# Flamingo block, attention phase: the value bias added by VectorE instead of TensorE, with VectorE, ScalarE, TensorE and GpSimd taking their work in another order

## The chip, the cores and the metric

The kernel runs on one core of one Trainium2 chip. The core has TensorE (PE in the profile), VectorE (DVE), ScalarE (ACT), GpSimd (POOL) and SyncE (SP, which only issues transfers). Each runs its own program in its own order; an instruction that needs another engine's result waits on a semaphore, and everything behind it on that engine waits with it. The metric is the device time of one execution in microseconds (us); lower is better. Matrix products can only be written to PSUM, and GpSimd can't read PSUM.

## The reference

```python
x = x + tanh(g_xattn) * xattn(layernorm(x), ctx, ctx, mask)      # x: 32 x 112 x 256, ctx: 32 x 375 x 256
x = x + tanh(g_ffn)   * ffn(layernorm(x))

def xattn(q, k, v, mask):                                        # per batch
    qp = relu(q @ Wq + bias_q); kp = relu(k @ Wk + bias_k); vp = relu(v @ Wv + bias_v)
    logits = relu(qp @ kp.T) / 16 + mask
    return relu(logits @ vp)                                     # no softmax here

def ffn(hs):
    # 16 heads of 8 (self attention with softmax over 112 positions), output product,
    # router: softmax over 8 experts, the best 2, then per expert gelu(. @ w1 + b1) @ w2 + b2
    return hs + 0.3 * moe_out
```

The change touches `vp = relu(v @ Wv + bias_v)`: the bias of the values and its relu.

## The kernel before

The kernel has two phases. In the first, a software pipeline runs over 32 batches. Iteration `i` works on five batches at once: `live(-1)` loads and normalises batch i+1, `live(0)` does the cross attention of batch i, `live(1)` the self attention's projections of batch i-1, `live(2)` its scores, softmax and weighted sum, `live(3)` the router, `live(4)` the placing of rows for the experts and their scatter to memory. Iterations -1 to 5 and 30 to 31 are written out; 6 to 29 are a loop of two iterations per turn (`Fori`). Each engine has its own function `iteration`, and the order of the statements in it is the engine's order of work, written by hand. The second phase runs 63 tiles of 128 routed rows through the experts, and then sums and stores. It is not touched by the change, apart from the hand-written end of the first phase (`last_softmax` and its neighbours, two or three batches long) that leads to it.

One iteration of TensorE starts with twelve score matmuls of batch i-2 (L573, into the PSUM tile `sc4`), then the context keys (L596, into `pa`), the transpose of `hs` (L624), the transpose of `ao` (L631), the values (L638 to L641, into `pa`), the first eight transposes of the softmax (L666), the prefix sums and the router (L678 to L683), the cross scores (L702), the projections (L710, L712), the second eight transposes (L666), the transpose of `xn` (L724), the cross output (L733), the weighted sum (L750), the query of the next batch (L556) and the transpose of `avT` (L771).

The context and the weights of keys and values are split in a high and a low part, so that three matmuls in a fast 32-bit format give nearly full precision. For the values the first matmul of each of three chunks adds the bias: a row of ones times `bv_r`, a tile in which the bias stands in a high and a low part:

```python
                    o = pa[0:KP, c // 2, (c % 2) * D:(c % 2 + 1) * D]
                    if d == 0:
                        mm(o, one_r[:, 0:KP], bv_r[:], start=True, stop=False)
```

ScalarE then moves the values out of PSUM with a relu, into `vp` (L1012 for chunks 0 and 1, L1014 for chunk 2). In the softmax VectorE takes the maximum of half the heads (`largest`, L1232) and subtracts it (`subtract`, L1239), ScalarE takes the exponential. `hs` is the normalised output of the cross attention (L1375), and needs 1/sqrt(variance) from GpSimd (L1672). `xn` is the normalised input of the next batch: VectorE's statistics (L1262, L1266), GpSimd's power and product (L1640 to L1646), ScalarE's scale and shift (L1044). `pe_` is the exponential of the router (L1038), on which a chain of some 20 small VectorE instructions works (L1304 to L1349).

Of the kernel before, what the change touches and what calls it, by code (L numbers as in the profile page):

```python
# [5 lines left out]
ALU = mybir.AluOpType  # L6
# [16 lines left out]
SH = 4  # L23
# [44 lines left out]
def flamingo_block(nc, A, out):  # L68
# [15 lines left out]
    with ExitStack() as ctx:  # L84
# [24 lines left out]
        bv_r = sb("bv_r", [128, D], F32R)  # L109
        one_r = sb("one_r", [128, KP + 1], F32R)  # L110
# [162 lines left out]
        s_bv = sem("s_bv")  # L273
# [17 lines left out]
        s_vpb = sem("s_vpb")  # L291
        s_vp_a = sem("s_vp_a")
# [255 lines left out]
        def _(pe):  # L548
# [11 lines left out]
            def iteration(i, par, live):  # L560
# [41 lines left out]
                if live(0):  # L602
# [8 lines left out]
                    pe.wait_ge(s_vp_b, pos(i))  # L611
# [31 lines left out]
                if static and i == 0:  # L643

                    pe.wait_ge(s_bv, 4)
# [27 lines left out]
                if live(3) or live(4):  # L673
                    pe.wait_ge(s_vp_b, i + 1)
                if live(4):

                    pe.wait_ge(s_route, route(b(4), R_OH))
                    mm(pa[:, 1, P_EXP:P_EXP + E], tri[:, :], oh[:, u(4), :], start=True, stop=True)  # L678
                    last = mm(pa[:, 1, P_EXP + E:P_EXP + 2 * E], one[:, :], oh[:, u(4), :], start=True, stop=True)
                if live(3):  # L680

                    pe.wait_ge(s_aoT_sb, b(3) + 1)
                    last = mm(pa[0:S, 1, P_RT:P_RT + E], aoT[:, u(3), :], rwf[:, :], start=True, stop=True)  # L683
                if live(3) or live(4):
                    last.then_inc(s_rt, 1)
# [8 lines left out]
                if live(0):  # L694
# [9 lines left out]
                    last.then_inc(s_sc, 1)  # L704
                if live(1):
# [158 lines left out]
            pe.wait_ge(s_vp_a, B)  # L864
# [10 lines left out]
            pe.wait_ge(s_vp_b, B)  # L875
# [91 lines left out]
        def _(act):  # L967
            a = nc.scalar.activation
            others = [
                (gates[:], A["gates"], s_gates), (bk[:], A["bk"], s_gates), (bv, A["bv"].partition_broadcast(128), s_gates),  # L970
# [8 lines left out]
            def iteration(i, par, live):  # L979
# [19 lines left out]
                if live(0):  # L999
# [36 lines left out]
                if live(3):  # L1036
                    act.wait_ge(s_route, route(b(3), R_NMX))
# [737 lines left out]
```

## Time and profile before

| | us |
|---|---|
| time, median of 3 runs (lowest, highest) | 712.02 (711.64, 716.87) |
| the profiled execution, own time | 714.42 |
| its span, first to last instruction | 712.6 |
| TensorE busy in the span | 651.0 (91%) |
| VectorE busy | 483.4 (68%) |
| ScalarE busy | 411.4 (58%) |
| GpSimd busy | 379.3 (53%) |

The span is what the trace shows, and the time is 1.8 us more than it. A busy share is a mean over both phases; the first phase has to be read by itself. The first score matmuls of a batch are at 40.67 us of the span and the last of the regular iterations at 450.10, so the batches take about 14.1 us each. Matmuls overlap: the duration of one is longer than the distance from its start to the next one's, and what a matmul costs is the distance.

### The profile page before, as it was taken

The numbers are of one execution on the slowest core, as the hardware profiler recorded it, in microseconds if no ns is written. First come the engines' busy times: TensorE is split into PE (matmuls) and PEld (weight loads), VectorE is DVE, ScalarE is ACT, GpSimd is POOL, SyncE is SP. The second block draws the span as 40 slices with busy tenths as digits, with TensorE's granted clock in tenths as the row PEclk, the third lists the DMA queues.
The fourth block names the chain that finished last, engine by engine and source line by source line (L and its number), as shares of the span: only waits on it lengthen the run. The fifth ranks groups of instructions, "written<-read, shape, count | busy, mean of one in ns | idle before, by whom it ended". The sixth has DMA issues, their size and how long they took to land.

```text
span 712.6 us, 20127 instructions
## 1 busy us (share of the span) xinstructions
PE 651.0 (91%) x5705; PEld 583.5 (82%) x5706; DVE 483.4 (68%) x1621; ACT 411.4 (58%) x1029; POOL 379.3 (53%) x583
## 2 busy tenths in 40 slices
PE   1999999999999999999999999979799999999920
PEld 1899998899899989998998899844699999999820
DVE  4257888888888888888888888795243433333356
ACT  1367777777777777777777777634244444343300
POOL 2355767766676667676767676653133333333320
PEclk9999999999999999999999999999899999999975
DMA  6255611211121111111111110043544444444589
GB/s 189 97 197 176 241 37 43 63 35 38 38 63 35 38 42 58 35 41 44 53 35 41 46 51 14 15 91 58 171 162 160 163 158 166 154 157 158 183 239 330
DMA packets 57797, 73.25 MB, mean 103 GB/s; under 512 B 7845, under 2 KB 40483, under 8 KB 57635
## 3 DMA queue, kind: packets, MB, share of 16 engines
q1 hardware_dynamic: 40114, 46.41, 21.1%
q10 hardware_dynamic: 12576, 15.35, 6.5%
q0 software_dynamic: 5072, 11.08, 4.7%
q8 instruction: 16, 0.26, 0.2%
q14 instruction: 19, 0.15, 0.1%
HBM read 39.43 MB, written 17.78 MB: 80 GB/s over the span
## 4 chain that ended last, share of the span: by engine, by line
PE 89%; DMA 5%; issue 2%; ACT 1%; DVE 1%; ACTq 1%; POOL 1%; SPq 0%; POOLq 0%; DVEq 0%
PE sc L959 15%; PE pa L596 10%; PE pa L946 8%; PE sc L666 6%; PE pm L702 6%; PE pm L733 6%; PE pm L556 5%; PE pm L710 4%; PE pa L750 4%; PE sc L573 4%; PE pa L641 3%; PE pa L639 3%; PE pa L640 3%; DMA w<-y_d 3%; PE pm L712 2%; PE pa L638 2%
## 5 line engine op out<-in xcount | busy, mean ns | idle before, releaser
L1160 ACT ACTIVATE pT<-pa,b1T 128x128 f32<-128x128 f32 x252 | 72.1, 368 | 107.6 <-PE pa L946 107.5
L1730 POOL DMA_INDIRECT y_d<-vp,kpT x63 | 62.0, 983 | 125.2 <-DVE vp L1575 119.0
L959 PE MATMUL sc<-w,pT 128*128 x504 | 119.4, 380 | 0.7 <-ACT pT L1160 0.5
L959 PEld LDWEIGHTS sc<-w,pT 128*128 128x128 f32 x504 | 91.1, 191 | 11.0 <-issue 1.1
L1570 DVE TENSOR_TENSOR vp<-sc,b 128x256 f32<-128x256 f32 x63 | 26.8, 425 | 96.6 <-PE sc L959 96.6
L1666 POOL TENSOR_SCALAR kx_lo<-k_lo,con 128x112 fp32r<-128x112 f32 x124 | 68.5, 565 | 8.3 <-DVE k_lo L1319 7.2
L946 PEld LDWEIGHTS pa<-pT,w 128*128 128x128 f32 x504 | 67.6, 196 | 4.8 <-issue 1.7
L1657 POOL DMA_INDIRECT rows_d<-row,slots x56 | 55.5, 992 | 29.7 <-issue 24.8
L946 PE MATMUL pa<-pT,w 128*128 128x128 f32 x504 | 68.4, 280 | 1.0 <-DVE pT L1566 0.6
L1239 DVE TENSOR_TENSOR pT<-sc,mx 112x896 f32<-112x896 f32 x60 | 65.5, 1092 | 2.9
L1232 DVE TENSOR_REDUCE mx<-sc 112x8 f32<-112x896 f32 x60 | 64.9, 1082 | 0.5
L1630 POOL TENSOR_TENSOR ctx_lo<-ctx_in,ctx_hi 128x750 fp32r<-128x750 f32 x32 | 53.1, 1660 | 19.4 <-ACT ctx_hi L995 14.4
L666 PE MATMUL sc<-con,pT 112*112 112x112 f32 x480 | 55.9, 259 | 0.0
L641 PE MATMUL pa<-wv_hi,ctx_lo 128*125 128x256 f32 x192 | 54.3, 283 | 0.0
L640 PE MATMUL pa<-wv_lo,ctx_hi 128*125 128x256 f32 x192 | 54.1, 282 | 0.0
L639 PE MATMUL pa<-wv_hi,ctx_hi 128*125 128x256 f32 x192 | 54.1, 282 | 0.0
L702 PE MATMUL pm<-qpT,kpT 128*125 128x112 f32 x384 | 49.3, 278 | 0.8 <-ACT qpT L1021 0.8
L666 PEld LDWEIGHTS sc<-con,pT 112*112 112x112 f32 x480 | 49.0, 133 | 0.1
L733 PE MATMUL pm<-vp,lgT 125*112 125x256 f32 x192 | 46.8, 380 | 0.4 <-DVE lgT L1292 0.4
L702 PEld LDWEIGHTS pm<-qpT,kpT 128*125 128x125 f32 x384 | 44.5, 189 | 0.9 <-ACT qpT L1021 0.9
L1061 ACT ACTIVATE kx_hi<-k_hi,con 128x112 fp32r<-128x112 f32 x124 | 37.7, 384 | 0.0
L596 PE MATMUL pa<-ctx_hi,wk_hi 128*128 128x376 f32 x128 | 36.2, 364 | 0.5 <-issue 0.5
(287 smaller groups left out, 1652.9 us busy)
## 6 DMA issues: line engine op xcount, KB each, us to landing
w<-w SPq DMA_DIRECT2D x59, 256.0 KB, 2.4
ctx_in<-in_ctx SPq DMA_DIRECT2D x32, 375.0 KB, 3.1
w<-in_w ACTq DMA_DIRECT2D x4, 2048.0 KB, 10.5
kpT<-rows_d SPq DMA_DIRECT2D x63, 65.0 KB, 1.9
xs<-in_x SPq DMA_DIRECT2D x32, 112.0 KB, 2.0
w<-y_d SPq DMA_DIRECT2D x16, 224.0 KB, 4.6
out<-xb ACTq DMA_DIRECT2D x16, 224.0 KB, 4.5
rows_d<-zrow SPq DMA_DIRECT2D x8, 260.0 KB, 4.7
```

Source lines behind the costliest of these rows:

```text
L596: last = mm(pa[:, m, 0:S2E], w[:, d, m * 128:(m + 1) * 128], x[:, u(0), d, :], start=start and d == 0, stop=stop and d == DC - 1)
L639: mm(o, ctx_hi[:, u(0), d, c * KP:(c + 1) * KP], wv_hi[:, d, :], start=False, stop=False)
L640: mm(o, ctx_hi[:, u(0), d, c * KP:(c + 1) * KP], wv_lo[:, d, :], start=False, stop=False)
L641: return mm(o, ctx_lo[:, u(0), d, c * KP:(c + 1) * KP], wv_hi[:, d, :], start=False, stop=d == DC - 1)
L666: last = nc.tensor.transpose(sc4[0:S, 2 * half_ + h // SH, (h % SH) * S:(h % SH + 1) * S], probs[:, 8 * half_ + h, :], ident[0:S, 0:S])
L702: last = mm(pm[1][0:KP, c * S:(c + 1) * S], kpT[:, u(0), d, c * KP:(c + 1) * KP], qpT[:, u(0), d, :], start=d == 0, stop=d == DC - 1)
L733: last = mm(pm[1][0:S, 0:D], lgT[:, u(0), c, :], vp[:, u(0), c, :], start=c == 0, stop=c == KC - 1)
L946: last = mm(pa[:, v, f * TILE:(f + 1) * TILE], w1s[:, k, f * 128:(f + 1) * 128], xtT[:, v, :], start=True, stop=True)
L959: last = mm(pt[:, v1, 0:D], hT[:, v1, f, :], w2[:, bass.ds(e, 1), f, :].rearrange("p o f -> p (o f)"), start=f == 0, stop=f == FC - 1)
L1160: last = a(hT[:, v, f, :], pa[:, v, f * TILE:(f + 1) * TILE], ACT.Gelu, bias=b1T[:, bass.ds(e, 1), f:f + 1].rearrange("p o f -> p (o f)"))
L1239: return v.tensor_tensor(probs[:, 8 * half_:8 * half_ + 8, :].rearrange("p (g j) t -> p g j t", g=2), sc4[0:S, g, 0:SH * S].rearrange("p g ...
L1666: last = g.tensor_scalar(kx_lo[:, j, :], k_lo[:], con[:, C_SELQ + j:C_SELQ + j + 1], None, ALU.mult)
```

## The change

Four things are changed, all in the first phase.

1. The three bias matmuls per batch, the tiles `bv_r` and `one_r` and the instructions that prepare them go. VectorE adds the bias (loaded to all partitions as `bv`) when it moves the values from PSUM to `vp`, in two instructions per batch (signals `s_va` and `s_vb`), and ScalarE takes the relu in place on `vp`, later in its order. Those on TensorE that waited for ScalarE because they write to `pa` again now wait for VectorE.
2. Two copies from PSUM, of `hs` turned (`hsT`) and of `xn` turned (`xnT`), go from VectorE to ScalarE.
3. The orders change. VectorE takes the first half's maximum at the end of the iteration before, ahead of `hs`; the statistics of the next batch come behind the bias adds; `lgT` comes ahead of the router, and the placing behind it. ScalarE does `xn` ahead of `pe_`. TensorE does the cross scores ahead of the router.
4. GpSimd does its four products for `kx_lo` (the masked remainder of k) between the two scatters of a batch, not behind both.

```diff
                     o = pa[0:KP, c // 2, (c % 2) * D:(c % 2 + 1) * D]
-                    if d == 0:
-                        mm(o, one_r[:, 0:KP], bv_r[:], start=True, stop=False)
-                    mm(o, ctx_hi[:, u(0), d, c * KP:(c + 1) * KP], wv_hi[:, d, :], start=False, stop=False)
+                    mm(o, ctx_hi[:, u(0), d, c * KP:(c + 1) * KP], wv_hi[:, d, :], start=d == 0, stop=False)
...
                     if live(0):
-                        pe.wait_ge(s_vp_a, i + 1)
+                        pe.wait_ge(s_va, i + 1)
...
-                if live(0):
-                    act.wait_ge(s_vpa, i + 1)
-                    a(vp[:, u(0), 0:2, :].rearrange("p c n -> p (c n)"), pa[0:KP, 0, :], ACT.Relu).then_inc(s_vp_a, 1)
-                    act.wait_ge(s_vpb, i + 1)
-                    a(vp[:, u(0), 2, :], pa[0:KP, 1, 0:D], ACT.Relu).then_inc(s_vp_b, 1)
+                if live(1):
+                    act.wait_ge(s_hsT, b(1) + 1)
+                    a(hsT[:, u(1), :, :].rearrange("p c s -> p (c s)"), pm[0][:, 0:DC * S], ACT.Copy).then_inc(s_hsT_sb, 1)
...
+                if live(0):
+                    act.wait_ge(s_va, i + 1)
+                    a(vp[:, u(0), 0:2, :], vp[:, u(0), 0:2, :], ACT.Relu).then_inc(s_vp_a, 1)
+                    act.wait_ge(s_vb, i + 1)
+                    a(vp[:, u(0), 2, :], vp[:, u(0), 2, :], ACT.Relu).then_inc(s_vp_b, 1)
...
+                if live(-1):
+                    act.wait_ge(s_xnT, i + 2)
+                    a(xnT[:, u(-1), :, :].rearrange("p c s -> p (c s)"), pa[:, 0, 0:DC * S], ACT.Copy).then_inc(s_xnT_sb, 1)
...
+                if live(0):
+                    dve.wait_ge(s_vpa, i + 1)
+                    v.tensor_tensor(vp[:, u(0), 0:2, :], pa[0:KP, 0, :].rearrange("p (c n) -> p c n", c=2),
+                                    bv[0:KP, :].unsqueeze(1).broadcast_to([KP, 2, D]), ALU.add).then_inc(s_va, 1)
+                    dve.wait_ge(s_vpb, i + 1)
+                    v.tensor_tensor(vp[:, u(0), 2, :], pa[0:KP, 1, 0:D], bv[0:KP, :], ALU.add).then_inc(s_vb, 1)
...
+                if live(1):
+                    largest(0, 1)
                 if live(0):
                     dve.wait_ge(s_rstd2, i + 1)
                     v.tensor_scalar(hs[:, u(0), :], x2[:, u(0), :], mv2[:, u(0), 0:1], rstd2[:, u(0), :],
```

Three places show the orders. Lines are those of each kernel's own file. `mx<-sc` is `largest`, `pT<-sc,mx` is `subtract`, `stats<-xs` and `mv<-stats` are the next batch's statistics, `m<-pe_` starts the router's chain.

VectorE, from the end of one iteration (batch outputs `ao`) into the next, before:

```order
L1371 TENSOR_TENSOR ao<-pa,rden 112x128 [waits s_row,s_rden]
L1375 TENSOR_SCALAR hs<-x,mv,rstd 112x256 [waits s_rstd2]
L1232 TENSOR_REDUCE mx<-sc 112x8 [waits s_s]
L1239 TENSOR_TENSOR pT<-sc,mx 112x896 [waits s_max,s_T0]
L1255 COPY hsT<-pm 128x224 [waits s_hsT]
L1232 TENSOR_REDUCE mx<-sc 112x8 [waits s_s]
L1239 TENSOR_TENSOR pT<-sc,mx 112x896 [waits s_max,s_T1]
L1262 BN_STATS stats<-xs 112x6 [waits s_xin0]
L1266 BN_AGGR mv<-stats 112x2 [waits s_stats,s_started]
L1274 TENSOR_TENSOR place<-pa,run 112x8 [waits s_run,s_rt]
```

and the same stretch in the changed kernel:

```order
L1358 TENSOR_TENSOR ao<-pa,rden 112x128 [waits s_row,s_rden]
L1221 TENSOR_REDUCE mx<-sc 112x8 [waits s_s]
L1364 TENSOR_SCALAR hs<-x,mv,rstd 112x256 [waits s_rstd2]
L1228 TENSOR_TENSOR pT<-sc,mx 112x896 [waits s_max,s_T0]
L1221 TENSOR_REDUCE mx<-sc 112x8 [waits s_s]
L1228 TENSOR_TENSOR pT<-sc,mx 112x896 [waits s_max,s_T1]
L1247 TENSOR_TENSOR vp<-pa,bv 125x512 [waits s_vpa]
L1250 TENSOR_TENSOR vp<-pa,bv 125x256 [waits s_vpb]
L1253 BN_STATS stats<-xs 112x6 [waits s_xin0]
L1257 BN_AGGR mv<-stats 112x2 [waits s_stats,s_started]
L1262 SCALAR_TENSOR_TENSOR lgT<-pm,maskT 125x336 [waits s_sc]
```

`hs` now stands behind a maximum, the copy of `hsT` is gone, and two bias adds stand ahead of the statistics.

ScalarE, from the second exponential to the weighted sum's copy, before:

```order
L1012 ACTIVATE vp<-pa 125x512 [waits s_vpa]
L1014 ACTIVATE vp<-pa 125x256 [waits s_vpb]
L1031 ACTIVATE pT<-pT 112x896 [waits s_sub1]
L1034 ACTIVATE pT<-sc 112x896 [waits s_av,s_T0]
L1038 ACTIVATE pe_,zs<-lg,nmx 112x8 [waits s_route]
L1044 ACTIVATE xn<-xs,nmr,rstd 112x256 [waits s_xnT,s_nmr]
L1049 ACTIVATE k_hi<-pm,fk_b 128x112 [waits s_s,s_qkv]
L1050 ACTIVATE q_hi<-pm,fq_b 128x112
L1053 ACTIVATE pT<-sc 112x896 [waits s_T1]
L1057 ACTIVATE vx<-pm 112x16x8 [waits s_q_lo]
```

and in the changed kernel:

```order
L1020 ACTIVATE pT<-pT 112x896 [waits s_sub1]
L1023 ACTIVATE pT<-sc 112x896 [waits s_av,s_T0]
L1027 ACTIVATE vp<-vp 125x512 [waits s_va]
L1029 ACTIVATE vp<-vp 125x256 [waits s_vb]
L1034 ACTIVATE xn<-xs,nmr,rstd 112x256 [waits s_xnT,s_nmr]
L1038 ACTIVATE pe_,zs<-lg,nmx 112x8 [waits s_route]
L1043 ACTIVATE k_hi<-pm,fk_b 128x112 [waits s_s,s_qkv]
L1044 ACTIVATE q_hi<-pm,fq_b 128x112
L1047 ACTIVATE pT<-sc 112x896 [waits s_T1]
L1051 ACTIVATE xnT<-pa 128x224 [waits s_xnT]
L1054 ACTIVATE vx<-pm 112x16x8 [waits s_q_lo]
```

The relu stands behind the copy of the first transposes, `pe_` behind `xn`, and the copy of `xnT` ahead of `vx`.

GpSimd, around the scatters (`rows_d`), before:

```order
L1646 TENSOR_SCALAR nmr<-mv,rstd 112x1 [waits s_rstd,s_started]
L1657 DMA rows_d<-row,slots 30720x130 [waits s_row,s_meta,s_dst,s_slots,s_started]
L1657 DMA rows_d<-row,slots 30720x130
L1666 TENSOR_SCALAR kx_lo<-k_lo,con 128x112 [waits s_k_lo,s_s,s_started]
L1666 TENSOR_SCALAR kx_lo<-k_lo,con 128x112 x3
```

and in the changed kernel:

```order
L1636 TENSOR_SCALAR nmr<-mv,rstd 112x1 [waits s_rstd,s_started]
L1646 DMA rows_d<-row,slots 30720x130 [waits s_row,s_meta,s_dst,s_slots,s_started]
L1655 TENSOR_SCALAR kx_lo<-k_lo,con 128x112 [waits s_k_lo,s_s,s_started]
L1655 TENSOR_SCALAR kx_lo<-k_lo,con 128x112 x3
L1658 DMA rows_d<-row,slots 30720x130
```

The second scatter now comes after the products for `kx_lo`.

## Rows read from the trace of the kernel before

**Rows 1.** Busy us (instructions) of PE, PEld, DVE, ACT, POOL from 200 to 300 us; clock, DMA.
```profile
200.00:300.00 100.00, 99.36 (x1004) 90.70 (x1003) 85.00 (x296) 73.15 (x170) 69.58 (x114) 1.00 0.15 43
```

**Rows 2.** Timeline of PE: start, length (us), line, operation, [idle before it].
```profile
209.92 0.47 PE L573 MATMUL sc<-kx_hi,q_hi 32*112 32x448 f32 x4 [0.16 <-issue]
...
214.01 0.28 PE L638 MATMUL pa<-bv_r,one_r 128*125 128x256 f32 x1
214.13 0.28 PE L639 MATMUL pa<-wv_hi,ctx_hi 128*125 128x256 f32 x1
...
223.63 0.38 PE L771 MATMUL pa<-con,avT 128*112 128x128 f32 x2
223.94 0.46 PE L573 MATMUL sc<-kx_hi,q_hi 32*112 32x448 f32 x4
...
238.22 0.47 PE L573 MATMUL sc<-kx_hi,q_hi 32*112 32x448 f32 x4 [0.16 <-issue]
```

**Rows 3.** Timeline of DVE, same columns, one batch of the loop.
```profile
213.74 1.08 DVE L1232 TENSOR_REDUCE mx<-sc 112x8 f32<-112x896 f32 x1
214.85 1.09 DVE L1239 TENSOR_TENSOR pT<-sc,mx 112x896 f32<-112x896 f32 x1
215.86 0.42 DVE L1262 BATCH_NORM_STATS2 stats<-xs 112x6 f32<-112x256 f32 x1
216.38 0.18 DVE L1266 BATCH_NORM_AGGREGATE mv<-stats 112x2 f32<-112x6 f32 x1
...
218.69 0.15 DVE L1304 TENSOR_REDUCE m<-pe_ 112x1 f32<-112x8 f32 x1
...
220.23 0.33 DVE L1319 SCALAR_TENSOR_TENSOR k_lo<-pm,fk_b,k_hi 128x112 f32<-128x112 f32 x1 [0.27 <-ACT q_hi L1050]
...
220.72 0.38 DVE L1325 COPY xnT<-pa 128x224 f32<-128x224 f32 x1
221.02 0.22 DVE L1329 SCALAR_TENSOR_TENSOR k<-pr,m,con 112x8 f32<-112x8 f32 x1
...
221.47 0.51 DVE L1336 TENSOR_SCALAR oh<-con,xo 112x8 f32<-112x8 f32 x1
...
222.89 0.47 DVE L1357 SCALAR_TENSOR_TENSOR x<-att,tanh_g,xs 112x256 f32<-112x256 f32 x1
...
224.35 0.29 DVE L1371 TENSOR_TENSOR ao<-pa,rden 112x128 f32<-112x128 f32 x1
225.07 0.47 DVE L1375 TENSOR_SCALAR hs<-x,mv,rstd 112x256 f32<-112x256 f32 x1 [0.43 <-POOL rstd L1672]
225.46 1.08 DVE L1232 TENSOR_REDUCE mx<-sc 112x8 f32<-112x896 f32 x1
```

**Rows 4.** Timeline of ACT, same columns.
```profile
217.92 0.30 ACT L1038 ACTIVATE pe_<-lg,nmx 112x8 f32<-112x8 f32 x1
...
218.22 0.59 ACT L1044 ACTIVATE xn<-xs,nmr,rstd 112x256 f32<-112x256 f32 x1
...
221.18 0.27 ACT L1057 ACTIVATE vx<-pm 112x128 f32<-112x128 f32 x1
...
222.79 0.36 ACT L1070 ACTIVATE avT<-pa 128x224 f32<-128x224 f32 x1
```

**Rows 5.** Timeline of POOL, same columns.
```profile
217.65 0.27 POOL L1646 TENSOR_SCALAR nmr<-mv,rstd 112x1 f32<-112x1 f32 x1 [0.17 <-POOL rstd L1642]
...
219.85 0.94 POOL L1657 DMA_INDIRECT rows_d<-row,slots  x1 [0.30 <-issue]
220.84 2.19 POOL L1666 TENSOR_SCALAR kx_lo<-k_lo,con 128x112 fp32r<-128x112 f32 x4
```

**Rows 6.** The tile rows_d, 200 to 230 us: POOL's scatters, from issue to landing.
```profile
DMA to landing us min/median/max: 2.3/2.4/2.4
```

**Rows 7.** Timeline of DVE behind the loop.
```profile
472.14 0.68 DVE L1474 TENSOR_TENSOR b1r<-pa,b1r 128x512 f32<-128x512 f32 x1
```

**Rows 8.** Timeline of PE behind the loop.
```profile
465.86 0.38 PE L860 MATMUL pm<-con,hs 112*128 112x112 f32 x2 [1.29 <-DVE hs L1375]
```

More of the change, by code:

```diff
@@ L672, in iteration @@
                     keys_on_partitions(0).then_inc(s_T0, 1)
[L673 to L685, printed above, removed]
                 if static and i == 1:
@@ L704, in iteration @@
                     last.then_inc(s_sc, 1)
+                if live(3) or live(4):
+                    pe.wait_ge(s_vb, i + 1)
+                if live(4):
+                    pe.wait_ge(s_route, route(b(4), R_OH))
+                    mm(pa[:, 1, P_EXP:P_EXP + E], tri[:, :], oh[:, u(4), :], start=True, stop=True)
+                    last = mm(pa[:, 1, P_EXP + E:P_EXP + 2 * E], one[:, :], oh[:, u(4), :], start=True, stop=True)
+                if live(3):
+                    pe.wait_ge(s_aoT_sb, b(3) + 1)
+                    last = mm(pa[0:S, 1, P_RT:P_RT + E], aoT[:, u(3), :], rwf[:, :], start=True, stop=True)
+                if live(3) or live(4):
+                    last.then_inc(s_rt, 1)
                 if live(1):
@@ L1045, in iteration @@
                         .then_inc(s_xn, 1)
+                if live(3):
+                    act.wait_ge(s_route, route(b(3), R_NMX))
+                    a(pe_[:, u(3), :], lg[:, u(3), :], ACT.Exp, bias=nmx[:, u(3), :], scale=1.0,
+                      accum_out=zs[:, u(3), :]).then_inc(s_pe, 1)
                 if live(1):
@@ L1289, in iteration @@
                     v.tensor_reduce(nmx[:, w, :], lg[:, w, :], AX.X, ALU.max, negate=True).then_inc(s_route, 1)
-                if live(0):
-                    dve.wait_ge(s_sc, i + 1)
-                    v.scalar_tensor_tensor(out=lgT[:, u(0), :, :].rearrange("p c s -> p (c s)"),
-                                               in0=pm[1][0:KP, 0:KC * S], scalar=0.0,
-                                               in1=maskT[:].rearrange("p c s -> p (c s)"),
-                                               op0=ALU.max, op1=ALU.add).then_inc(s_lgT, 1)
+                if live(4):
+                    w4, old = u(4), u(5)
+                    dve.wait_ge(s_rt, b(3) + 1)
+                    dve.wait_ge(s_run, pos(b(4)))
+                    v.tensor_tensor(place[:, w4, :], pa[0:S, 1, P_EXP:P_EXP + E], run[0:S, old, :], ALU.add).then_inc(s_place, 1)
+                    v.tensor_tensor(run[:, w4, :], pa[:, 1, P_EXP + E:P_EXP + 2 * E], run[:, old, :], ALU.add).then_inc(s_run, 1)
+                    dve.wait_ge(s_place, b(4) + 1)
+                    v.scalar_tensor_tensor(out=pick1[:, w4, :], in0=oh1[:, w4, :], scalar=1.0, in1=place[:, w4, :],
+                                           op0=ALU.mult, op1=ALU.mult, accum_out=slotf[:, w4, 0:1])
+                    v.scalar_tensor_tensor(out=pick2[:, w4, :], in0=oh2[:, w4, :], scalar=1.0, in1=place[:, w4, :],
+                                           op0=ALU.mult, op1=ALU.mult, accum_out=slotf[:, w4, 1:2]).then_inc(s_slotf, 1)
+                    dve.wait_ge(s_slotf, b(4) + 1)
+                    v.tensor_copy(slots[:, w4, :], slotf[:, w4, :]).then_inc(s_slots, 1)
                 if static and i == 1:
@@ L1655, in iteration @@
                     pool.wait_ge(s_dst, n0)
-                    for k in range(2):
-                        g.indirect_dma_start(rows_d[:, :], bass.IndirectOffsetOnAxis(ap=slots[:, w, k:k + 1], axis=0),
-                                             row[:, w, k, :], None).then_inc(s_scat[w], 16)
+                    g.indirect_dma_start(rows_d[:, :], bass.IndirectOffsetOnAxis(ap=slots[:, w, 0:1], axis=0),
+                                         row[:, w, 0, :], None).then_inc(s_scat[w], 16)
                 if live(1):
```

83 lines of the change are left out of this document (27 added, 56 removed).

## The prediction

> **What bounds the kernel now.** I read the busy table of a stretch of the first phase, then TensorE's timeline over two batches, then those of the other engines over the same batches, and last the end of the phase. In the busy table the reader is to see that TensorE is busy 99.36 of 100 us at the full clock of 2.4 GHz, while VectorE with 85.00, ScalarE with 73.15 and GpSimd with 69.58 have room [rows 1]. TensorE's timeline shows how long a batch takes: its scores start at 209.92, 223.94 and 238.22 [rows 2]. That is 14.02 and 14.28 us; each second batch is 0.26 longer, with an idle piece of 0.16 ahead of it, which is the turn of the loop (two iterations per turn). The mean is 14.15. No other engine is waited for inside a batch. So a matmul less is time gained, until another engine's chain is as long as what is left; that is the question of this case. The second phase, some 210 us, isn't touched.
>
> **TensorE's share of the change.** The duration of a bias matmul, 0.28 us, isn't its cost, since the next starts 0.12 after it (214.01 to 214.13) [rows 2]. Three per batch are 0.36. TensorE's own batch would then take 14.02 - 0.36 = 13.66, and 13.79 with half a turn. Over 32 batches this is 11.5 us, the most that the change can bring. The cross scores ahead of the router, and the wait for VectorE in place of ScalarE, move nothing on TensorE by themselves.
>
> **VectorE's share.** Gone are two copies of PSUM, 0.38 each (220.72), of which 0.30 is kept from the next instruction [rows 3]. Added are the bias adds of 512 and 256 elements. The nearest row is the same operation, one operand from PSUM and one from SBUF, 512 elements: 0.68 [rows 7]. With the 128 elements of `ao` at 0.29 [rows 3] this makes about 1.0 ns per element, so 0.42 for 256; next to an instruction that waits for nothing 0.60 and 0.34. Work per batch goes from 85.00% of 14.15 = 12.0 to about 12.4 us. By work alone VectorE still fits into 13.8. But its order is a chain with other engines in it, and so I lay this chain out from the first maximum of a batch (L = 0) to that of the next, from distances between starts [rows 3]:
>
> - maximum 1.00 (1.08 less 0.08 of overlap), `hs` 0.39 (225.07 to 225.46), subtraction 1.01 (214.85 to 215.86), second maximum 1.11 (213.74 to 214.85), second subtraction 1.01: 4.52. GpSimd's power for `hs`, for which VectorE stood 0.43 before, now runs under the maximum.
> - bias adds 0.60 and 0.34, statistics 0.52 (215.86 to 216.38): 5.98.
> - GpSimd's three small instructions: from 216.38 to 217.65 + 0.27, 1.54 [rows 3, 5]: 7.52. ScalarE starts `xn` at 7.57, and now `pe_` behind it: `xn` 0.59 less overlap, 0.50; `pe_` occupies ScalarE for 0.30 and its sum is read some 0.1 later; with the signal I take 0.44 [rows 4]: 8.51. VectorE does `lgT`, the logits and the placing meanwhile, some 1.3 us of work in 2.5, and then stands.
> - the router's chain up to `k_lo`: 218.69 to 220.23 less the 0.27 that it waited, 1.27; `k_lo` and `q_lo` 0.49; the second half of the router 1.87 (221.02 to 222.89), in which the product of 8 elements at 221.47 takes 0.51 while GpSimd works on `kx_lo`; from `x2` to `ao` 1.46; `ao` 0.21 [rows 3, 5]: 13.81.
>
> So VectorE's chain takes 13.81, and for the loop's turn I take half of what a turn costs TensorE at two batches, 0.06: 13.87. It is longer than TensorE's 13.79, by less than I can tell. All 0.36 can't be had, 0.28 can: 14.15 - 13.87.
>
> **ScalarE's share.** It gets both copies and keeps the two relus, with SBUF as source. One branch of it returns to TensorE: `q_lo` ends at L + 10.36, `vx` follows, from `vx` to the start of `avT` are 1.61 (221.18 to 222.79), `avT` takes 0.36 [rows 4], and the last transposes 0.31 (223.63 to 223.94) [rows 2]: TensorE can start the next scores at L + 12.7, and the next maximum can start a little under 1 us later (an estimate for twelve matmuls), at L + 13.7. This is shorter than 13.81, but by 0.1 only. The copy of `xnT` lies ahead of `vx`, behind the second transposes, and is hidden by VectorE's `q_lo`. The relus have to be over before `xn` at L + 7.57. Their price from SBUF lies between 0.60 + 0.38 (as the copies of PSUM of this width, by the width of `avT`) and 0.8 + 0.6 (`xn`, 256 elements from SBUF, takes 0.59 [rows 4]). At the low end ScalarE is idle ahead of `xn`, at the high end it is just ready; I take the low end. (The Trainium skill, VectorE: DVE Perf Modes, "The TRN2 errata", gives ScalarE a fixed 224 cycles from SBUF and 172 from PSUM; an estimate from it is 0.04 us more for each relu, near the low end. No run here shows it yet.)
>
> **GpSimd's share.** `kx_lo` no longer stands behind the second scatter (0.94 from 219.85 [rows 5]), and starts when `k_lo` is there, at L + 10.1; with 2.19 it is over at L + 12.3, in time for its use in the scores at L + 13.2. The second scatter then runs from about L + 12.6 to 13.6, and the variance for `hs` is due at L + 13.4, so it is 0.2 late, under the maximum. The scatter lands 2.4 us after its issue [rows 6], at L + 15.0, which is 1.2 into the next batch; `row` and, behind it, `ctx_lo` wait for that. GpSimd is then ready for the next statistics about a us before they come. Price: none; if that cover went, a delay of GpSimd would go into `xn` in full.
>
> **Ends.** In the first two batches TensorE waits anyway, and the statistics for `xn` come behind the bias adds, 0.9 later; I take the 0.36 each as lost. In the last two the 0.36 stay, but TensorE stands 1.29 for `hs` there [rows 8], and `hs` comes 1.21 after the start of `ao` rather than 0.72 (224.35 to 225.07 [rows 3]): 0.49 lost of 0.72.
>
> **Sum.** 28 batches x 0.28 = 7.8, ends 0.2: 8.0. From the profiled execution's own 714.42 this leaves 706.4. That execution was 2.4 above the median of 712.02, so I forecast 704.0 for the median.
>
> **Rivals.**
>
> *TensorE stays the bound.* The second half of the router varies from batch to batch with what GpSimd does beside it, and `kx_lo` meets other instructions now; 0.08 less in VectorE's chain is enough. Then 30 x 0.36 + 0.2 = 11.0 us, 701.0.
>
> *A chain that I have too short.* ScalarE's relus at the high end, or the landing of the scatter through `row` and `ctx_lo`, push `xn`, with it `pe_` and all of VectorE behind it. At 0.2 more than 13.87 the gain is 0.08 a batch, 2.2 us: about 709.5. For it speaks that three chains lie within 0.2; against it that each starts with some reserve.
>
> *VectorE's adds stand behind GpSimd.* The 0.51 at 221.47 shows that a small VectorE instruction on SBUF can be held up while GpSimd computes [rows 3, 5]. The adds fall where GpSimd has its product and sum for `hs` and `xb`. One add held for one GpSimd instruction of about 0.55 (2.19 / 4) makes the chain 14.42, 0.27 over the batch of before, and 28 x 0.27 = 7.6 slower: 720. It decides from 0.28 on, at which the gain is gone. Against it: subtractions and maxima from PSUM in the same places keep to 1.09 and 1.08. (The Trainium skill, SBUF — State Buffer, "SBUF: two separate sides", says that GpSimd and VectorE lock a shared pair of ports, VectorE in its two-port modes or with two SBUF inputs. The adds have one input in PSUM, so by that rule they are free and this rival falls; the sum is the same.)
>
> *Nothing to see.* The reordering was for chains that weren't late, and the waits move within the batch: the gain on TensorE comes back as a wait of the same size, 712.
>
> **How the numbers follow.** Forecast (702.5 to 706.5) 0.40, TensorE the bound 0.25, too short a chain 0.20, nothing 0.05, slower rival 0.10. A measurement of this kernel tells about 1%, 7 us, from no change: faster is below 704.9, slower above 719.1. Faster: 0.25 and two thirds of 0.40, 0.52. Slower: 0.08 (the rival at 720 reaches a little under the line). Same: 0.40. The range goes from 700.5 (TensorE the bound, all batches) to 711.5, and leaves out the slower rival and about 0.08 of the rest.
>
> **What would show it.** In the changed profile scores should start 13.8 to 13.9 us apart on average; the values should end 0.36 earlier in a batch; VectorE should have no wait for GpSimd's `rstd` ahead of `hs`, but one for ScalarE's `pe_` of 0.8 to 1.2 us a batch; the adds should take about 0.68 and 0.42; TensorE should show small idle pieces ahead of the scores or the turning of `avT`. Wrong would be: adds of 0.9 or more; a wait of TensorE of over 0.2 inside a batch; a wait of GpSimd for the scatter's landing that reaches `xn`.

## The result, and the profile after

The changed kernel is slower: 718.54 us, median of ten runs (715.78 to 721.4), beside 713.38 for the kernel before on the same chip, median of ten (711.29 to 716.87). The ratio is 1.0075, interval 1.006 to 1.0089: slower beyond the scatter of the runs, and still inside the 1% that the prediction calls no change. The median lies outside the forecast range of 700.5 to 711.5, above it, and the forecast was a gain. The profiled execution is the shortest of the ten (715.78, span 713.7), 2.8 below their median. It is read against the 714.42 (span 712.6) of before, and so shows only 1.1 us of the 5 between the medians.

The busy table of the same stretch, columns as in [rows 1]:

```profile
200.00:300.00 100.00, 96.86 (x974) 87.49 (x973) 83.22 (x295) 75.31 (x182) 69.19 (x113) 1.00 0.15 44
```

TensorE has three matmuls less in a batch and is no longer full: 96.86 in place of 99.36, at the same full clock. Its timeline, answering [rows 2]:

```profile
211.81 0.46 PE L569 MATMUL sc<-kx_hi,q_hi 32*112 32x448 f32 x4 [0.41 <-issue]
...
225.18 0.38 PE L762 MATMUL pa<-con,avT 128*112 128x128 f32 x2
225.49 0.47 PE L569 MATMUL sc<-kx_hi,q_hi 32*112 32x448 f32 x4
...
239.45 0.40 PE L762 MATMUL pa<-con,avT 128*112 128x128 f32 x2 [0.25 <-ACT avT L1067]
240.26 0.47 PE L569 MATMUL sc<-kx_hi,q_hi 32*112 32x448 f32 x4 [0.41 <-issue]
```

One batch takes 13.68 and the next 14.77, mean 14.23, against 14.15 before. The first of each pair is the 13.66 that TensorE's share of the prediction gave; the second is 1.1 longer, of which TensorE stands 0.25 for ScalarE's `avT` and 0.41 in the turn of the loop, and the rest is smaller pieces inside the batch. The waits from 100 to 400 us (engine, line, what was waited for: us in total, times, longest) say where to look:

```profile
POOL row L1604 <- DMA rows_d<-row,slots: 37.2, 21, 2.4
...
POOL rows_d L1646 <- DVE slots L1286: 21.9, 18, 1.5
...
ACT xn L1034 <- POOL nmr L1636: 13.7, 21, 1.2
DVE m L1295 <- ACT pe_ L1038: 13.1, 21, 1.2
```

GpSimd stands 37 us for the landing of the second scatter, which is more than any wait in the table. The wait of VectorE's `hs` for GpSimd's power [rows 3] is gone. On GpSimd `row` is the copy of `ao` into the rows that the scatters send, `tok` a small copy beside it, and `ctx_lo`, `att` and `xb` are its work for the cross attention, ahead of the statistics (`vare`, `rstd`, `nmr`) that `xn` needs. The timeline of GpSimd in the long batch, answering [rows 5]:

```profile
222.84 2.28 POOL L1655 TENSOR_SCALAR kx_lo<-k_lo,con 128x112 fp32r<-128x112 f32 x4
225.29 0.98 POOL L1658 DMA_INDIRECT rows_d<-row,slots  x1 [0.17 <-issue]
...
229.34 0.40 POOL L1604 COPY row<-ao 112x256 f32<-112x256 f32 x1 [2.20 <-DMA rows_d<-row,slots]
...
229.83 1.66 POOL L1620 TENSOR_TENSOR ctx_lo<-ctx_in,ctx_hi 128x750 fp32r<-128x750 f32 x1
...
233.28 0.19 POOL L1630 TENSOR_TENSOR vare<-mv,eps 112x1 f32<-112x1 f32 x1
...
234.28 0.27 POOL L1636 TENSOR_SCALAR nmr<-mv,rstd 112x1 f32<-112x1 f32 x1 [0.17 <-POOL rstd L1632]
```

The statistics that `vare` needs are there from 232.49 (VectorE's rows, below), so `vare` starts 0.79 late, with no idle time ahead of it: GpSimd is then still working off what the landing held up. ScalarE, answering [rows 4]:

```profile
232.68 0.62 ACT L1027 ACTIVATE vp<-vp 125x512 f32<-125x512 f32 x1
233.20 0.41 ACT L1029 ACTIVATE vp<-vp 125x256 f32<-125x256 f32 x1
234.59 0.60 ACT L1034 ACTIVATE xn<-xs,nmr,rstd 112x256 f32<-112x256 f32 x1 [0.98 <-POOL nmr L1636]
235.09 0.29 ACT L1038 ACTIVATE pe_<-lg,nmx 112x8 f32<-112x8 f32 x1
```

VectorE, answering [rows 3]:

```profile
226.41 1.09 DVE L1221 TENSOR_REDUCE mx<-sc 112x8 f32<-112x896 f32 x1
227.42 0.41 DVE L1364 TENSOR_SCALAR hs<-x,mv,rstd 112x256 f32<-112x256 f32 x1
...
230.87 0.68 DVE L1247 TENSOR_TENSOR vp<-pa,bv 125x512 f32<-125x512 f32 x1
231.46 0.41 DVE L1250 TENSOR_TENSOR vp<-pa,bv 125x256 f32<-125x256 f32 x1
...
232.31 0.18 DVE L1257 BATCH_NORM_AGGREGATE mv<-stats 112x2 f32<-112x6 f32 x1
...
235.50 0.16 DVE L1295 TENSOR_REDUCE m<-pe_ 112x1 f32<-112x8 f32 x1 [0.93 <-ACT pe_ L1038]
```

So the late landing goes through `row` and `ctx_lo` into `nmr`, from there into `xn`, into `pe_` (which the change put behind `xn`), and with it into VectorE's router and `k_lo`. The part from 222 to 242 us of the chain of work that ended last (start, length, what) runs just so:

```profile
225.29 3.90 DMA rows_d<-row,slots
...
229.87 1.62 POOL ctx_lo L1620
...
234.30 0.26 POOL nmr L1636
...
235.09 0.39 ACT pe_ L1038 x2
...
236.70 0.17 DVE k_lo L1310
...
239.45 0.40 PE pa L762 x2
```

Why does it land late? The tile's view gives the landings of the second scatter alone, 200 to 400 us, answering [rows 6]:

```profile
DMA to landing us min/median/max: 2.7/3.5/4.0
```

The first scatter keeps to 2.4/2.4/2.5 there. And SyncE's queue issues, right behind the second one's issue at 225.29:

```profile
225.35 0.33 SPq L460 DMA_DIRECT2D xs<-in_x  x1
225.88 0.34 SPq L456 DMA_DIRECT2D ctx_in<-in_ctx  x1
```

These are the next `x` (112 KB) and context (375 KB). SyncE releases them with `x2` of the batch (the VectorE line `x<-att,tanh_g,xs`); before, they went out at 223.52, behind both scatters (218.51 and 219.85). Split off and moved behind `kx_lo`, the second scatter is issued in the same moment as they are. That it is slow because of them is so far only a coincidence in time; experiments four and twelve test it.

### The profile page after: what moved, and what is told of

Read it like the earlier page. It is cut to its first block, busy times and chain, and to the rows that moved or that the text cites. A ratio compares the mean times of both kernels' runs of the same rounds, so it can differ in the third digit from the quotient of the medians.

```text
span 713.7 us, 19982 instructions
## 1 busy us (share of the span) xinstructions
PE 645.0 (90%) x5609; PEld 573.6 (80%) x5610; DVE 477.8 (67%) x1617; ACT 422.7 (59%) x1092; POOL 379.3 (53%) x583
## 4 chain that ended last, share of the span: by engine, by line
PE 50%; POOL 16%; DMA 13%; issue 7%; DVE 6%; ACT 5%; ACTq 1%; POOLq 1%; SPq 0%; DVEq 0%
PE sc L950 15%; PE pa L937 8%; DMA rows_d<-row,slots 8%; PE pa L592 6%; POOL kx_lo L1655 4%; POOL ctx_lo L1620 3%; PE pm L680 3%; DMA w<-y_d 3%; ACT kx_hi L1058 2%; PE sc L657 2%; POOL att L1625 2%; PE sc L569 2%; POOL rows_d L1646 2%; PE pa L633 2%; PE pa L634 2%
## 5 line engine op out<-in xcount | busy, mean ns | idle before, releaser
L633 PE MATMUL pa<-wv_hi,ctx_hi 128*125 128x256 f32 x192 | 56.7, 295 | 0.0
L1646 POOL DMA_INDIRECT rows_d<-row,slots x28 | 29.2, 1042 | 35.9 <-DVE slots L1286 33.3
L680 PE MATMUL pm<-qpT,kpT 128*125 128x112 f32 x384 | 47.3, 273 | 0.8 <-ACT qpT L1010 0.8
L992 ACT ACTIVATE kpT<-pa,bk 128x375 f32<-128x375 f32 x32 | 18.4, 575 | 33.9 <-PE pa L592 33.9
L1020 ACT ACTIVATE pT<-pT 112x896 f32<-112x896 f32 x30 | 28.6, 952 | 16.6 <-DVE pT L1228 16.6
```

The costliest lines, as they stand in the source:

```text
L680: last = mm(pm[1][0:KP, c * S:(c + 1) * S], kpT[:, u(0), d, c * KP:(c + 1) * KP], qpT[:, u(0), d, :], start=d == 0, stop=d == DC - 1)
```

## The experiments

Ratios are to the kernel before, run beside it on the same chip, with 95% intervals. Experiments one to four ran on one chip, five to eight on a second, nine to twelve on a third, with the kernel before at 714.89, 715.26 and 712.71; across these groups only ratios can be compared. "Batches" are the distances of the scores in the middle of the loop.

**One: both scatters ahead of `kx_lo`,** the rest as in the changed kernel.

```diff
-                    g.indirect_dma_start(rows_d[:, :], ...slots[:, w, 0:1]..., row[:, w, 0, :], None).then_inc(s_scat[w], 16)
+                    for k in range(2):
+                        g.indirect_dma_start(rows_d[:, :], ...slots[:, w, k:k + 1]..., row[:, w, k, :], None).then_inc(s_scat[w], 16)
...
-                if live(4):
-                    g.indirect_dma_start(rows_d[:, :], ...slots[:, w, 1:2]..., row[:, w, 1, :], None).then_inc(s_scat[w], 16)
```

> The changed kernel with both scatters of a batch ahead of kx_lo again. Theory (landing): in the changed kernel the second scatter is issued when SyncE issues the next x and context, lands in 3.5 to 4.0 us rather than 2.4, and GpSimd's row waits for it, which delays xn, pe_ and VectorE. Without the split the wait ahead of row (37.2 us in 21 batches) goes to nearly 0, scores start 13.8 to 13.9 us apart, and the time is 704 to 707. Rival (chain): VectorE's own longer chain is the loss; then the time stays at 715 to 718 and VectorE still waits 0.6 a batch for pe_.

Measured: 716.45, ratio 1.0022 (1.0006 to 1.0038). All landings are back at 2.3 to 2.4 and `row` waits for none, but the batches are 13.67 and 14.47. That the landing was all of it, with 704 to 707 expected, has missed. The timeline shows a second cause:

```profile
231.15 1.04 POOL L1647 DMA_INDIRECT rows_d<-row,slots  x1 [1.48 <-DVE slots L1286]
...
232.49 0.94 POOL L1647 DMA_INDIRECT rows_d<-row,slots  x1 [0.30 <-DVE k_lo L1310]
...
233.47 2.19 POOL L1656 TENSOR_SCALAR kx_lo<-k_lo,con 128x112 fp32r<-128x112 f32 x4
...
235.39 0.47 PE L569 MATMUL sc<-kx_hi,q_hi 32*112 32x448 f32 x4 [0.34 <-issue]
```

With the placing behind the bias adds, `slots` comes later, GpSimd waits 1.48 for it, and two scatters ahead of `kx_lo` push that to 0.27 past the start of the scores; the weight load for it then waits (5.5 us at 11 batches). By this the reordered VectorE needs the split; the eighth experiment tests it.

**Two: the split alone,** in the kernel before (the same edit the other way round).

```diff
-                    for k in range(2):
-                        g.indirect_dma_start(rows_d[:, :], ...slots[:, w, k:k + 1]..., row[:, w, k, :], None).then_inc(s_scat[w], 16)
+                    g.indirect_dma_start(rows_d[:, :], ...slots[:, w, 0:1]..., row[:, w, 0, :], None).then_inc(s_scat[w], 16)
... (kx_lo)
+                if live(4):
+                    g.indirect_dma_start(rows_d[:, :], ...slots[:, w, 1:2]..., row[:, w, 1, :], None).then_inc(s_scat[w], 16)
```

> The kernel before with kx_lo between the two scatters and nothing else. Theory (landing): row waits 1.5 to 2.2 us a batch; of this the kernel before has 1.55 us of reserve ahead of the statistics, and xn has 1.3 more ahead of TensorE, so little is lost in the loop: 713 to 717, most of it in the batches that run beside the experts' weight loads. Rival (chain): nothing moves, 713.

Measured: 714.95 beside 714.89, ratio 1.0003 (0.9987 to 1.0019), batches unchanged. The landing takes 2.6 to 3.6 here as well, and `row` waits 23.9 us for it, at no cost:

```profile
POOL row L1614 <- DMA rows_d<-row,slots: 23.9, 21, 1.8
...
POOL vare L1640 <- DVE mv L1266: 14.4, 21, 0.9
```

GpSimd reaches `vare` early all the same and still waits for its statistics (14.4 us, in the kernel before 31.4). The slow landing belongs to the split, the loss to the split in a kernel whose chain no longer has this reserve.

**Three: `row` and `tok` behind `xb`,** so that `ctx_lo`, `att` and `xb` (some 3.4 us) run while the scatter lands; the rest as in the changed kernel.

```diff
@@ GpSimd's iteration, at its start
-                if live(3):
-                    ... (the waits, the copy to row, the copy to tok)
                 if live(1):
                     ... (ctx_lo, att)
                     g.tensor_tensor(at(xb, b(1)), x2[:, u(1), :], att[:, u(1), :], ALU.add).then_inc(s_base, 1)
+                if live(3):
+                    ... (the same lines)
```

> The changed kernel, scatters still split, but GpSimd's row and tok moved behind xb, where the scatter has long landed. Theory (landing): the wait for the landing is hidden by ctx_lo, att and xb; row and tok, 0.5 us, now lie ahead of the next statistics; 704 to 708. Rival (chain): 715 to 718.

Measured: 707.84 beside 714.89, ratio 0.9922 (0.9893 to 0.9951); span 704.2. The mean of its batches is 13.89, but hardly a batch takes that long: they alternate between 13.67 and 14.10, with TensorE's only idle piece of any size in the turn of the loop.

```profile
204.51 0.47 PE L569 MATMUL sc<-kx_hi,q_hi 32*112 32x448 f32 x4 [0.33 <-issue]
...
218.19 0.46 PE L569 MATMUL sc<-kx_hi,q_hi 32*112 32x448 f32 x4
...
232.32 0.47 PE L569 MATMUL sc<-kx_hi,q_hi 32*112 32x448 f32 x4 [0.38 <-issue]
```

GpSimd's timeline of a batch:

```profile
224.28 0.39 POOL L1623 COPY row<-ao 112x256 f32<-112x256 f32 x1
...
225.27 0.19 POOL L1630 TENSOR_TENSOR vare<-mv,eps 112x1 f32<-112x1 f32 x1 [0.47 <-DVE mv L1257]
...
231.68 0.98 POOL L1658 DMA_INDIRECT rows_d<-row,slots  x1 [0.16 <-issue]
```

The tile's view of this kernel's second scatter, 200 to 400 us:

```profile
DMA to landing us min/median/max: 2.9/3.3/4.1
```

The landing is as slow as in the changed kernel, but nothing waits for it: `row` has no idle time ahead of it and `vare` waits 0.47 for its statistics. VectorE stands for `pe_` 5.8 us in 22 batches in place of 13.1 in 21. This one move of two copies turns a loss of 0.75% into a gain of 0.8%.

**Four: the loads later.** SyncE waits with `xs` and `ctx_in` for the copy of the first keys; `row` stays where the change has it.

```diff
                 sp.wait_ge(s_x2, pos(b - 1))
+                if not (static and b < 2):
+                    sp.wait_ge(s_kpT0, b)
```

> The changed kernel, in which SyncE waits for kpT of the next iteration, some 2.7 us, before it issues the next x and context. Theory (landing), its second half: alone on the transfer engines the second scatter lands in 2.4 us, the wait ahead of row falls from 1.8 to some 0.9 us a batch (GpSimd still reaches row before the landing), and the time is 706 to 711. Rival (position alone): the landing stays at 3.5 to 4.0 us and the time at 717 to 719.

Measured: 725.81, ratio 1.0153 (1.0104 to 1.0203): slower, where 706 to 711 was expected. In the loop's middle it does what was expected, landings of 2.3 to 2.5 and batches of 13.67 and 14.12. But the first scores start at 43.60 rather than 39.15, and four early batches take 15 to 17 us: beside the 2 MB loads of the experts' weights the late loads come too late (`xs` lands in 4.3 to 6.8 us between 40 and 110, in the changed kernel's loop in 1.9 to 2.1), VectorE stands 8.5 us for `xs` between 40 and 125 us, and TensorE 8.2 for the `xn` behind it. The edit has two effects, and the last experiment parts them.

**Five: the bias alone on VectorE,** in the kernel before, relus in place in SBUF behind the first transposes' copy, no other reordering.

```diff
+                    v.tensor_tensor(vp[:, u(0), 0:2, :], pa[0:KP, 0, :]..., bv[0:KP, :]..., ALU.add).then_inc(s_va, 1)
+                    v.tensor_tensor(vp[:, u(0), 2, :], pa[0:KP, 1, 0:D], bv[0:KP, :], ALU.add).then_inc(s_vb, 1)
...
                 if live(3) or live(4):
-                    pe.wait_ge(s_vp_b, i + 1)
+                    pe.wait_ge(s_vb, i + 1)
```

> The kernel before with the bias added by VectorE (and the relu on ScalarE behind the copy of the first transposes) and no other change: both copies stay with VectorE, all other orders are those of before. VectorE's work grows by 0.94 us a batch; before it stood 1.5 us a batch, 0.4 ahead of hs and 0.3 ahead of k_lo in waits that stay, so its batch becomes 14.0 or a little more against TensorE's 13.8: 709 to 714. If the copies and the new orders are needed to have anything of the 0.36 us, it is 714 or more; if TensorE's saving comes through in full without them, 703.

Measured: 737.66, ratio 1.0318 (1.03 to 1.0335), batches 14.71 and 15.04: the forecast of 709 to 714 missed, and what came is the branch in which the copies or the new orders are needed. TensorE's router writes into the bank of the values, which is only free after the second add, and the router stands ahead of the cross scores; the program waits there for `s_vb`:

```profile
211.92 0.18 PE L669 MATMUL pa<-oh,tri 112*128 112x8 bf16 x1 [0.97 <-DVE vp L1248]
```

**Six: the split and `row` later in the kernel before,** a control for the third: the diff of the third on top of that of the second.

> The kernel before, with the split of the scatters and with row and tok behind xb. A control for the version that has both in the changed kernel: there TensorE had idle pieces, here it has none in the loop, so moving GpSimd's work gives nothing, 713 to 715. If row behind xb is a gain by itself, it is 710 or less, and the gain of the version with both isn't that of the changed kernel.

Measured: 714.54 beside 715.26, ratio 0.9988 (0.9976 to 0.9999), batches 14.02 and 14.28 as before. With TensorE full, moving `row` gives nothing, or 0.2% at most.

**Seven: the third, with four batches in a turn of the loop.**

```diff
-            with eng.Fori(lo, hi - 1, 2) as i:
-                iteration(i, 0, lambda lag: True)
-                iteration(i + 1, 1, lambda lag: True)
+            with eng.Fori(lo, hi - 3, 4) as i:
+                for k in range(4):
+                    iteration(i + k, k % 2, lambda lag: True)
```

> The changed kernel with row and tok behind xb (707.8 us), and with four batches in a turn of the loop rather than two. There the batches take 13.67 and, with the loop's turn, 14.10: 0.43 a turn. Six turns less: 2.6 us, 705. If what the turn costs comes from longer programs to fetch, it is the same or slower.

Measured: 707.09 beside 715.26, ratio 0.9874 (0.9836 to 0.9912), four runs of 702.57 to 707.84; 705 was expected. Batches are 13.67, 13.69, 13.66 and 14.09, on average 13.78: the turn costs about 0.42 wherever it stands, so half as many turns are half the cost. Three batches of four run at TensorE's 13.66 to 13.69, one behind the other.

**Eight: both scatters together and `row` later,** the diffs of the first and the third.

> The changed kernel with both scatters together again ahead of kx_lo, and with row and tok behind xb. In the run with both scatters together the time stayed at 716.5; its trace shows GpSimd waiting 1.5 us a batch for the slots (VectorE does the placing later than before), then both scatters, then kx_lo, and TensorE's scores waiting for kx_lo. Theory (kx_lo late): row was no part of that, so row behind xb leaves it at 714 to 717. Rival (landing again): the time falls to 708 as with the split.

Measured: 715.05, ratio 0.9993 (0.9978 to 1.0009), batches 13.67 and 14.46, the weight load again waiting 5.5 us at 11 batches for `kx_lo`. From the third experiment (0.9922) it differs only in the split. So what keeps the first experiment slow isn't `row` but `kx_lo`, late behind two scatters.

**Nine: the fifth, with the cross scores ahead of the router** on TensorE, as in the change.

```diff
-                if live(3) or live(4):
-                    pe.wait_ge(s_vb, i + 1)
-                ... (the two matmuls of oh, the one of aoT)
 ... (cross scores)
                     last.then_inc(s_sc, 1)
+                if live(3) or live(4):
+                    pe.wait_ge(s_vb, i + 1)
+                ... (the same)
```

> The bias by VectorE alone took 737.7 us, and its trace has TensorE waiting 0.9 us a batch ahead of the router for VectorE's second bias add, which frees the bank that the router writes. This kernel adds one thing: TensorE does the cross scores (1.3 us) ahead of the router, as in the changed kernel. Theory (bank): the wait goes, 28 x 0.9 = 25 us less, 712 to 717. Rival (VectorE too full with both copies): VectorE waited only 1.5 us a batch and its chain keeps the batch at 14.5 or more, 723 to 737.

Measured: 719.63 beside 712.71, ratio 1.0096 (1.0071 to 1.0121), batches 14.19 and 14.49; 712 to 717 was expected. TensorE's wait for the add is nearly gone (1.4 us in 9 batches, 18.1 in 20 in the fifth), and with it some 15 to 16 of the 22 us that the fifth had lost, each taken against the kernel before beside it; the reordering of TensorE is what makes the bias bearable. The rest (14.34 beside 14.15 on average) is left: VectorE's two copies are still on it here, `xn` and `kx_lo` are later (TensorE's weight loads wait 3.4 and 4.0 us for them), and GpSimd waits up to 2.5 us for the statistics. It wasn't taken apart further.

**Ten: the third, with `pe_` ahead of `xn`** on ScalarE, as the kernel before has it.

```diff
+                if live(3):
+                    act.wait_ge(s_route, route(b(3), R_NMX))
+                    a(pe_[:, u(3), :], lg[:, u(3), :], ACT.Exp, bias=nmx[:, u(3), :], scale=1.0,
+                      accum_out=zs[:, u(3), :]).then_inc(s_pe, 1)
                 if live(-1):
                     ... (xn)
-                ... (the same lines)
```

> The changed kernel with row and tok behind xb (707.8 us), and with pe_ ahead of xn again on ScalarE. VectorE waits 0.26 us a batch for pe_ there. With pe_ first the router's chain starts up to 0.37 earlier, xn 0.3 later with 0.9 of reserve ahead of TensorE. If my chain (VectorE through pe_) sets the batches with the loop's turn, 14.10 goes to 13.9 and the time to 705; if ScalarE's vx, kx_hi, att and avT or the turn itself set it, it stays at 708.

Measured: 707.32, ratio 0.9925 (0.9906 to 0.9944), batches the same 13.67 and 14.10. VectorE doesn't stand for `pe_` any more, but 13.1 us in place of 5.8 for `att`: a wait that has moved. With two batches a turn this order is worth nothing, and VectorE's chain through `pe_` isn't what sets the longer batch.

**Eleven: the seventh and the tenth together,** with both diffs.

> The version with four batches in a turn, and with pe_ ahead of xn. With four in a turn the batches took 13.67 except one in four with 14.09, median 707.1. If pe_ first helps, 703 to 706; if not, 707.

Measured: 701.97 (701.43 to 704.79), ratio 0.9859 (0.9836 to 0.9883). It is the lowest ratio of this study, 1.4% below the kernel before and about 2% below the changed one (0.9859 against 1.0075), but its interval overlaps that of the seventh (0.9836 to 0.9912), and of the 5.1 us between their medians the kernel before makes 2.55 on this chip as well. Its profiled execution is 5.5 us shorter than the seventh's (span 700.0 beside 705.5) at the same batches (13.67, 13.68, 13.67, 14.08): from the first scores to the last of the regular iterations are 399.3 here and 398.9 there. What differs lies behind them, 261.9 beside 267.2, where the seventh's profile also shows the lower granted clock (0.969 over the whole, here 0.975). The seventh's lowest run is 702.57. So nothing of the step is shown to come from `pe_`, though 703 to 706 was to be its sign.

**Twelve: the fourth, but only from batch 10 on,** behind the experts' loads.

```diff
-            with sp.Fori(2, B - 1, 2) as b:
+            with sp.Fori(2, 9, 2) as b:
                 load_batch(b, 0)
                 load_batch(b + 1, 1)
+            with sp.Fori(10, B - 1, 2) as b:
+                load_batch(b, 0, True)
+                load_batch(b + 1, 1, True)
```

> The changed kernel with SyncE's loads of x and context issued later, but from batch 10 on only, so that the batches beside the experts' weight loads, which lost about 12 us in the run with all loads later, keep the early loads. In that run the later batches took 13.67 and 14.13, as with row behind xb. Theory (landing): scatters, GpSimd's order and all else are those of the changed kernel, only the collision goes: 20 batches x 0.35 = 7 us less, 710 to 712. If the later batches owed their speed to something else, 716 or more.

Measured: 710.65 beside 712.71, ratio 0.9971 (0.995 to 0.9991). Its tile view and its waits:

```profile
DMA to landing us min/median/max: 2.3/2.4/2.7
```

```profile
POOL row L1609 <- DMA rows_d<-row,slots: 18.5, 22, 2.3
```

With `row` and both scatters left as in the change, the later loads bring the landing back to 2.4, halve GpSimd's wait and give batches of 13.67 and 14.13. That the loads are what the second scatter collides with is so shown from the other end, and 710 to 712 was expected. What is missing to the ratio of the third experiment lies in the first batches, which keep the early loads and take up to 16.77.

## Why the prediction was wrong

The forecast was 704.0 and faster; the kernel is 718.54, 0.75% slower than before. By the prediction's own steps:

*TensorE's share: right, but for the turn.* 0.36 a batch is saved: in the middle of the loop every batch without a turn takes 13.66 to 13.68. The turn, which cost 0.26 before, costs 0.43 in the third experiment; the prediction let it stay as it was.

*VectorE's share: the instructions right, the chain too long.* The adds take 0.68 and 0.41 (0.68 and 0.42 foreseen), the next starts after 0.59 and 0.33. `hs` costs 0.32 (227.42 to 227.74, 0.39 foreseen), and its wait is gone. VectorE's rows of the batch without a turn, from one first maximum to the next (226.41):

```profile
212.74 1.09 DVE L1221 TENSOR_REDUCE mx<-sc 112x8 f32<-112x896 f32 x1 [0.40 <-PE sc L569]
...
218.63 0.18 DVE L1257 BATCH_NORM_AGGREGATE mv<-stats 112x2 f32<-112x6 f32 x1
...
221.12 0.16 DVE L1295 TENSOR_REDUCE m<-pe_ 112x1 f32<-112x8 f32 x1 [0.24 <-ACT pe_ L1038]
...
222.31 0.33 DVE L1310 SCALAR_TENSOR_TENSOR k_lo<-pm,fk_b,k_hi 128x112 f32<-128x112 f32 x1
...
222.80 0.22 DVE L1316 SCALAR_TENSOR_TENSOR k<-pr,m,con 112x8 f32<-112x8 f32 x1
...
223.25 0.28 DVE L1323 TENSOR_SCALAR oh<-con,xo 112x8 f32<-112x8 f32 x1
...
224.65 0.54 DVE L1344 SCALAR_TENSOR_TENSOR x<-att,tanh_g,xs 112x256 f32<-112x256 f32 x1 [0.26 <-ACT att L1063]
...
226.12 0.29 DVE L1358 TENSOR_TENSOR ao<-pa,rden 112x128 f32<-112x128 f32 x1
```

Up to `pe_` it is L + 8.38, foreseen 8.51. The second half of the router takes 1.85 to `x2`, of which 0.26 is a wait for ScalarE's `att`, so 1.59 of its own against 1.87: the product of 8 elements takes 0.28 rather than 0.51. The whole is 13.67 in place of 13.81, that wait included, while TensorE has no idle piece there: it is TensorE's 13.66 that sets this batch, not VectorE's chain. The wait for `pe_`, foreseen as 0.8 to 1.2 a batch, is 0.24 here and 0.93 in the long batch. "All 0.36 can't be had" failed: in the batches without a turn they were had, as the rival "TensorE stays the bound" said, and for its reason. That the third experiment's mean of 13.89 meets the foreseen 13.87 is luck. The prediction had 13.81 for every batch and 0.06 for the turn; measured are 13.67 and 0.43 in every second batch, which is 0.21. One error is 0.14 too much, the other 0.15 too little.

*ScalarE's share: right, at the low end.* The relus from SBUF take 0.62 and 0.41, and ScalarE is idle ahead of `xn`, for 0.28 in the short batch too. (The Trainium skill, VectorE: DVE Perf Modes, "The TRN2 errata", gives ScalarE 52 fixed cycles more from SBUF than from PSUM, by the estimate in the prediction 0.64 and 0.42; the traces agree within 0.02, with 0.62 and 0.41 here and 0.60 and 0.38 from PSUM before.)

*GpSimd's share: this step failed, and it alone turns the result round.* "The scatter lands 2.4 us after its issue ... Price: none" took the landing from a place where no load is issued beside it. Where the change puts it, SyncE issues 487 KB of loads within 0.6 to 0.9 us of it, and it takes 3.5 (median), up to 4.0. `row` waits up to 2.4 for it. The reserve of "about a us" was there, and in the batch without a turn it just suffices (`xn` 0.28 late, as in the third experiment); in the other the landing takes 3.9, and `xn` is 0.98 late. The prediction looked at which queues the scatter was moved past on GpSimd and not at what SyncE's queue does at that time, where the loads follow `x2` (at 223.52 before); none of its rows is on SyncE. That is the part of the rival "a chain that I have too short" which named "the landing of the scatter through `row` and `ctx_lo`"; its path was right, and its price of 0.2 a batch too small: 14.23 less the third experiment's 13.89 is 0.34. Two of the signs that the prediction named as wrong are there, the wait for the landing that reaches `xn` and a wait of TensorE of over 0.2 inside a batch (0.25 for `avT`). Two experiments remove the failed step, one by letting nothing wait for the landing (707.84), one by making it fast (710.65), and a third shows that the landing grows by the split alone (2.9, harmless there).

*The sum.* With the failed step repaired, the profiled span falls from 712.6 to 704.2, which is 8.4 beside the foreseen 8.0. In the medians it is 7.05. The closeness rests on the two errors of VectorE's chain and the turn, which cancel; it doesn't confirm the terms.

*Ends: a size was off.* Nothing was lost at the start: scores begin at 39.15, before at 40.67, 1.5 earlier. The wait for `hs` behind the loop is 1.77, before 1.29 [rows 8], 0.48 more where 0.49 was foreseen. What the landing does early wasn't foreseen at all: where ScalarE's queue issues the experts' biases as well (512 KB at 80.21, 1024 KB at 80.61, the scatter at 80.27) it takes 6.3, `row` waits 4.62 for it, and the batch takes 16.73.

*The balance.* From the first scores to the last of the regular iterations (29 batches) it is 413.7 us, before 409.4: 4.3 more. Of that 2.9 lie in the first six batches (87.3 beside 84.4) and 1.4 in the 23 that follow. The start gives 1.5 back and the part behind those last scores 1.7 (260.8 beside 262.5), which makes the 1.1 of the spans. The last is mostly work that the change doesn't touch, and the seventh and eleventh kernels differ there by 5.3; so it can be scatter between runs. Why the median lies 2.8 above the profiled execution stays open: the early batches, where landings are slowest, are a candidate, and nothing here tests it.

*The other rivals.* VectorE's adds aren't held by GpSimd: 0.68 and 0.41 with `att` and `xb`, or `ctx_lo` and `att`, running beside them. (The Trainium skill, SBUF — State Buffer, "SBUF: two separate sides", frees an add with one input in PSUM from the shared ports; the trace agrees, with these two numbers.) "Nothing to see" gave 712 and has another mechanism: the gain on TensorE did come, and a loss of its own ate it.

## What to carry to other kernels

A DMA that is moved has to be costed at its new time: list what every other queue issues within a few us of it, and take its landing from a place with the same company. When an instruction waits for a landing and its engine works in order, move it behind those that don't wait, before anything else. And parts of a reordering can need each other: here the placing behind the adds makes the split necessary, the split makes `row` wait, and any one of them judged alone (1.0003 for the split, 1.0318 for the bias) says nothing of the version with all of them and `row` moved (0.9922). A mean over batches that alternate hides which of them a chain explains: look at the batches one by one before a mean is taken for a confirmation.

## What the runs showed of the hardware

A scatter of 112 rows of 520 bytes from GpSimd's queue lands in 2.4 us where no load is issued beside it, in 2.9 (median) when issued 0.4 us ahead of a load of 112 KB and 0.9 to 1.2 ahead of one of 375 KB (experiment two, 208.24 and 208.62), in 3.5 when the first of them is issued in the same moment (0.06 behind), and in 6.3, once, beside 2 MB of loads in all (112, 375, 512 and 1024 KB, issued within 0.6 us of it).

A turn of the loop costs TensorE 0.26 before the change and 0.41 to 0.43 after it, in the versions that have the new order and no other wait (three, seven, ten, eleven); idle ahead of the scores goes from 0.16 to between 0.33 and 0.41. It isn't `pe_` (experiment ten) nor the number of batches in a turn (seven). The fifth, without the new order, has 0.33, and the ninth, in which only TensorE has it, 0.30, both at 0.16 idle. What in the new order makes the turn dearer was not found.
